# Attention probabilities transposed in five chunks per eight heads in place of six, with narrower value tiles

### What does this kernel compute?

```python
# x (4, 2048, 512), ctx (4, 77, 512), bias (4, 16, 2048, 77); 16 heads of 32
qp = (layernorm(x) @ wq.T).reshape(B, N, H, D) / D ** 0.5
kp, vp = (ctx @ wk.T).reshape(B, -1, H, D), (ctx @ wv.T).reshape(B, -1, H, D)
attn = softmax(einsum('bnhd,bmhd->bhnm', qp, kp) + bias, axis=-1)
x = x + einsum('bhnm,bmhd->bnhd', attn, vp).reshape(B, N, C) @ wp.T + proj_b
h = gelu(block_quant(layernorm(x)) @ block_quant(w_fc).T + b_fc)
x = x + block_quant(h) @ block_quant(w_proj).T + b_proj
```

### Which lines change?

A chunk is now cut from the 616 columns of eight heads and not from the 308 of four: five chunks of 124 rows in place of twice three of 103. In each half, chunks 0 and 1 lie in the first four heads, chunks 2, 3 and 4 need all eight. Chunks 0 to 4 touch 2, 3, 2, 3 and 2 heads, and a chunk multiplies the columns of these heads alone (66 or 99 in place of 132); only the first of the five starts the accumulation in the PSUM bank of its half. The last chunk begins four rows early (492), and its first four rows of `vals` stay zero. The pieces of (head, key) rows that SyncE copies into `vals` become 12 in place of 6, each for two halves in place of four groups.

```diff
--- before.py
+++ after.py
@@ -44,13 +44,18 @@
     HG = P // HD
     G = HEADS // HG
     GK = HG * KEYS
+    HH = HEADS // 2
     SC = HEADS * KEYS
-    HH = HEADS // 2
-    NPT = -(-GK // P)
-    PR = -(-GK // NPT)
-    STARTS = [min(c * PR, GK - PR) for c in range(NPT)]
+    HK = HH * KEYS
+    NPT = -(-HK // P)
+    PR = -(-HK // NPT)
+    STARTS = [min(c * PR, HK - PR) for c in range(NPT)]
+    PIECES = [[c for c in range(NPT) if (STARTS[c] + PR > GK) == bool(part)] for part in range(2)]
     VD = HD + 1
     GV = HG * VD
+    FIRST_HEAD = [STARTS[c] // KEYS for c in range(NPT)]
+    HEADS_IN = [(STARTS[c] + PR - 1) // KEYS - FIRST_HEAD[c] + 1 for c in range(NPT)]
+    HV = max(HEADS_IN)
     TILES = S // P
     QT = 4
     NB, XB = F // BLOCK, D // BLOCK
@@ -83,10 +88,10 @@
         wpj_t = sb("wpj_t", [P, FC, D], BF16)
         keys_hi = sb("keys_hi", [P, G, GK], F32R)
         keys_lo = sb("keys_lo", [P, G, GK], F32R)
-        pairs = sb("pairs", [P, G * NPT * (GV + P)], F32)
-
-        vals = pairs[:, 0:G * NPT * GV].rearrange("p (g c n) -> p g c n", g=G, c=NPT)
-        prob_t = pairs[:, G * NPT * GV:].rearrange("p (g n) -> p g n", g=G)
+        pairs = sb("pairs", [P, 2 * NPT * (HV * VD + P)], F32)
+
+        vals = pairs[:, 0:2 * NPT * HV * VD].rearrange("p (f c n) -> p f c n", f=2, c=NPT)
+        prob_t = pairs[:, 2 * NPT * HV * VD:].rearrange("p (f c n) -> p f c n", f=2, c=NPT)
         x_all = sb("x_all", [P, TILES, D], F32)
         projb_all = sb("projb_all", [P, D], F32)
 
@@ -219,7 +224,7 @@
             while i < STARTS[c] + PR:
                 h, k = divmod(i, KEYS)
                 n = min(KEYS - k, STARTS[c] + PR - i)
-                runs.append((c, i - STARTS[c], k, n, h))
+                runs.append((c, i - STARTS[c], k, n, h, h - FIRST_HEAD[c]))
                 i += n
 
         block = stack.enter_context(nc.Block())
@@ -253,9 +258,9 @@
 
                 sp.wait_ge(v_rows_ready, 1)
                 sp.wait_ge(zeroed, 7)
-                for c, r, k, n, h in runs:
-                    src = v_rows[k:k + n].rearrange("k (g h) v -> k g h v", h=HG)[:, :, h, :]
-                    sp.dma_start(vals[r:r + n, :, c, h * VD:(h + 1) * VD], src).then_inc(vals_placed, 16)
+                for c, r, k, n, h, slot in runs:
+                    src = v_rows[k:k + n].rearrange("k (f h) v -> k f h v", h=HH)[:, :, h, :]
+                    sp.dma_start(vals[r:r + n, :, c, slot * VD:(slot + 1) * VD], src).then_inc(vals_placed, 16)
 
             for t in range(QT):
                 load_x(t)
@@ -426,7 +431,9 @@
                 if g == 0:
                     at_least(act, av_done, 2 * t)
                 act.wait_ge(t2_done, G * t + g + 1)
-                nc.scalar.copy(prob_t[0:PR, g, :], bank[TP_BANKS[g % 2]][0:PR, 0:NPT * P]).then_inc(prob_t_ready, 1)
+                pieces = PIECES[g % 2]
+                nc.scalar.copy(prob_t[0:PR, g // 2, pieces[0]:pieces[-1] + 1, :].rearrange("p c n -> p (c n)"),
+                               bank[TP_BANKS[g % 2]][0:PR, 0:len(pieces) * P]).then_inc(prob_t_ready, 1)
 
             def evacuate_o(t):
                 act.wait_ge(to_done, t + 1)
@@ -901,9 +908,9 @@
                     at_least(pe, o_lo_ready, t)
                 else:
                     pe.wait_ge(prob_t_ready, G * t + g - 1)
-                for c in range(NPT):
-                    first = g * GK + STARTS[c]
-                    last = nc.tensor.transpose(bank[TP_BANKS[g % 2]][0:PR, c * P:(c + 1) * P],
+                for i, c in enumerate(PIECES[g % 2]):
+                    first = g // 2 * HK + STARTS[c]
+                    last = nc.tensor.transpose(bank[TP_BANKS[g % 2]][0:PR, i * P:(i + 1) * P],
                                                prob[:, t % 2, first:first + PR], ident[:])
                 last.then_inc(t2_done, 1)
 
@@ -911,10 +918,12 @@
                 if g == 0:
                     at_least(pe, o_ready, t)
                 pe.wait_ge(prob_t_ready, G * t + g + 1)
-                dst = bank[AV_BANK + g // 2][:, g % 2 * GV:(g % 2 + 1) * GV]
-                for c in range(NPT):
-                    last = nc.tensor.matmul(dst, prob_t[0:PR, g, c * P:(c + 1) * P], vals[0:PR, g, c, :],
-                                            start=c == 0, stop=c == NPT - 1)
+                for c in PIECES[g % 2]:
+                    heads = slice(FIRST_HEAD[c] * VD, (FIRST_HEAD[c] + HEADS_IN[c]) * VD)
+
+                    last = nc.tensor.matmul(bank[AV_BANK + g // 2][:, heads], prob_t[0:PR, g // 2, c, :],
+                                            vals[0:PR, g // 2, c, 0:HEADS_IN[c] * VD],
+                                            start=c == 0, stop=c == NPT - 1, skip_group_check=True)
                 if g % 2:
                     last.then_inc(av_done, 1)
```

### What does the profiler show before the change?

How to read it: one execution, slowest core, us unless ns; L and a number is a source line. 1 busy time by engine, 2 the same in 40 slices (tenths; PEclk the granted TensorE clock), 3 DMA queues, 4 the chain that set the end, 5 groups by cost and what they waited for, 6 DMA issues and landing times.

```text
span 224.8 us, 4441 instructions; the slowest of 8 cores (219.8 to 224.8 us)
## 1 busy us (share of the span) xinstructions
PE 194.6 (87%) x1263; PEld 146.1 (65%) x1272; DVE 183.1 (81%) x280; ACT 127.8 (57%) x274; POOL 162.8 (72%) x142
## 2 busy tenths in 40 slices
PE   5479999988999999999999879999668787876774
PEld 5469757877889888898999569654324353442431
DVE  2597558898628678898989698999999999999951
ACT  0070524989566367879888874265454645446430
POOL 2473000997959789899999197968979898987760
PEclk9855699999999999999999996999999999999999
DMA  5999996347070436445104100000000101011012
GB/s 122 265 323 332 301 283 191 66 139 265 3 277 25 172 130 197 173 154 212 55 1 124 67 0 3 0 0 1 1 16 34 48 0 51 0 47 47 3 53 88
DMA packets 11055, 24.00 MB, mean 107 GB/s; under 512 B 2456, under 2 KB 3480, under 8 KB 10392
## 3 DMA queue, kind: packets, MB, share of 16 engines
q1 hardware_dynamic: 11032, 23.72, 32.8%
HBM read 21.46 MB, written 2.10 MB: 105 GB/s over the span
## 4 chain that ended last, share of the span: by engine, by line
PE 50%; DVE 22%; issue 10%; DMA 5%; ACT 5%; POOL 5%; DVEq 1%; SPq 1%; ACTq 0%; POOLq 0%
PE psum L916 7%; PE psum L966 5%; DVE ham L696 4%; PE psum L984 4%; DVE hid L691 3%; PE psum L1000 3%; PE psum L906 3%; DMA hid<-w_proj 3%; PE psum L871 3%; PE psum L874 3%; PE psum L931 3%; PE psum L878 3%; DMA x_all<-x 3%; PE psum L932 3%; PE psum L937 2%
## 5 line engine op out<-in xcount | busy, mean ns | idle before, releaser
L313 POOL TENSOR_TENSOR hid<-hid,hmag 128x2048 f32<-128x2048 f32 x8 | 29.2, 3647 | 23.7 <-DVE hmag L652 23.7
L422 ACT ACTIVATE prob<-prob,nmx 128x77 f32<-128x77 f32 x128 | 34.7, 358 | 2.1 <-DVE nmx L613 2.1
L984 PE MATMUL psum<-wpj_t,prob 128*128 128x512 bf16 x127 | 29.8, 379 | 5.5 <-ACT prob L471 5.4
L316 POOL TENSOR_TENSOR hq<-hid,hmag 128x2048 bf16<-128x2048 f32 x8 | 29.2, 3648 | 1.1
L389 POOL TENSOR_TENSOR hq<-hid,hmag 128x512 bf16<-128x512 f32 x24 | 27.5, 1170 | 3.4 <-DVE hid L713 3.4
L966 PE MATMUL psum<-wfc_t,xn 128*128 128x512 bf16 x120 | 28.7, 379 | 1.0 <-ACT xn L460 0.6
L916 PE MATMUL psum<-pairs 103*128 103x132 f32 x192 | 25.4, 280 | 2.5 <-ACT pairs L429 1.8
L916 PEld LDWEIGHTS psum<-pairs 103*128 103x128 f32 x192 | 23.1, 190 | 3.9 <-issue 3.6
L466 ACT ACTIVATE hid<-hid 128x512 f32<-128x512 f32 x24 | 15.0, 630 | 18.2 <-DVE hid L691 18.0
L984 PEld LDWEIGHTS psum<-wpj_t,prob 128*128 128x128 bf16 x128 | 11.7, 97 | 19.1 <-issue 7.3
L471 ACT COPY prob<-psum 128x1024 bf16<-128x1024 bf16 x16 | 16.1, 1010 | 12.3 <-PE psum L975 12.3
(11 more groups left out here) (103 smaller groups left out, 473.3 us busy)
## 6 DMA issues: line engine op xcount, KB each, us to landing
bias_in<-bias SPq DMA_DIRECT2D x8, 616.0 KB, 7.6
hid<-w_fc SPq DMA_DIRECT2D x4, 1024.0 KB, 11.4
hid<-w_proj SPq DMA_DIRECT2D x4, 1024.0 KB, 6.0
x_all<-x SPq DMA_DIRECT2D x8, 256.0 KB, 7.4
out<-x_all SPq DMA_DIRECT2D x8, 256.0 KB, 2.0
wfc_t<-wk SPq DMA_DIRECT2D x1, 1024.0 KB, 9.2
wpj_t<-wq SPq DMA_DIRECT2D x2, 512.0 KB, 11.1
wfc_t<-wv SPq DMA_DIRECT2D x1, 1024.0 KB, 12.7
```

What stands on the lines that cost most here:

```text
L313: nc.gpsimd.tensor_tensor(w, w, magic, ALU.add).then_inc(wchunk_sum, 1)
L316: nc.gpsimd.tensor_tensor(by_block(hq[:, c % 2, :], NB), w, magic, ALU.subtract).then_inc(wchunk_q, 1)
L422: last = nc.scalar.activation(part, part, ACT.Exp, bias=nmx[:, t % 2, h:h + 1])
L984: last = nc.tensor.matmul(bank[D_BANKS[t % 2]], hq_t[:, t % 2, c, :], wpj_t[:, c, :], start=c == 0, stop=c == FC - 1)
```

### What were the times without the change?

| | before |
|---|---|
| time, median of 3 (us) | 226.75 (226.55 to 227.3) |
| profiled execution, span of the slowest core (us) | 224.8 |
| spans of the eight cores (us) | 219.8 to 224.8 |
| TensorE busy / weight loads | 194.6 (87%) / 146.1 (65%) |
| VectorE busy | 183.1 (81%) |
| GpSimd busy | 162.8 (72%) |
| ScalarE busy | 127.8 (57%) |

### Faster or slower?

The edit cost 1.2% of the run time.

The kernel after takes 229.12 us (228.56 to 230.17) against 226.75 us: slower by 2.4 us between the medians, ratio 1.0125 (95% interval 1.0096 to 1.0154). Every ratio here is taken over the executions in the faster of the chip's two states alone and so differs a little from that of the medians.

The account below looks back on a forecast made before the run. Attention was taken as bound by an almost never idle TensorE, with the weight-chunk load loop close behind. Of 6.5 us saved in eight tiles, 1.6 + 2.2 = 3.8 us arrives, placing costs nothing: 223.0 us, range 220.8 to 225.8.

Parts of the forecast that it names:

- Twelve issues end about when the first product is ready and cost nothing: Placing of values before the attention products: twelve issues end about when the first product is ready, costing nothing.
- The estimate of 4 us more: SyncE's placing of values: going from six issues in 5.42 us to twelve was estimated to take 4 us more.
- The strongest way to the other side is 3 us from the twelve issues, 228 us: Twelve issues delay first product and loads behind by 3 us, load loop keeps it, savings swallowed: 228 us; slower 0.07.
- A product costs at least 105 ns, set by its weight load: TensorE's attention products: narrower columns don't shrink them below an estimated full-clock floor of 105 ns, set by weight load.
- 3.8 us of 6.5 arrive: Eight attention tiles save 6.5 us on TensorE; 1.6 + 2.2 = 3.8 us reaches the feed-forward tiles, which keep it.
- the prediction counted 1.6: Tiles 0 and 1 hand on their whole 1.6 us, since the chunks quantized next wait for TensorE's work.
- nothing is gained (18.32 and 18.33 us), as forecast: Tiles 2 and 3: VectorE waits for weight chunk loads, so their 1.6 us is mostly lost.
- the prediction counted 2.2: Tiles 4 to 7 have slack against the load loop: 2.2 us of their 3.2 us arrives.

### Why was the prediction wrong?

**The main cause.** The kernel got slower because the values of the products are in place too late, and the larger part of that comes from the order of twelve small copies. The change cut the (head, key) rows into twelve pieces, and the second of them has 47 rows. Behind it, on four of eight cores, the third issue took 2.46 to 6.28 us instead of 0.90 us, while the first loads were still in flight (DMA share 0.92 to 1.04 on core 1 from 28 to 36 us). TensorE waited 2.9 to 6.7 us for the values, and, having been idle, ran tile 0 at half clock (granted 0.50, 238 ns for a product that takes 109 ns at full clock). On the slowest core the wait was 2.9 us, 1.7 us more than on an undisturbed one, and GpSimd began its third weight chunk 4.7 us later (70.20 against 65.49 us), though it had begun the first at the same time (38.85 and 38.90 us). With the pieces of 47, 17, 34 and 43 rows moved back, everything else as in the change, no issue took over 1.08 us and the kernel took 226.25 us against 229.12 us; with these four in front it took 230.07 us. With half of the pieces left out, the wait was gone and the time 226.07 us. That the order decides is shown by these times; the long issue needs loads in flight and a piece that few engines carry in front of it. That it is a full queue which holds SyncE is argued and not shown.

**"Twelve issues end about when the first product is ready and cost nothing": this step failed.** This is the step that turned a gain into a loss. The estimate of 4 us more was near what an undisturbed core shows (10.27 us in place of 5.42 us). Two things were missed. The last copy lands 2.2 us after its issue begins, 1.3 us after the issue ends, so even an undisturbed core waits 1.2 us; the old kernel with its six copies cut into twelve, and no issue over 1.34 us, waited 1.4 us and took 227.37 us, 0.4% more. And an issue is not a fixed price: the six in 5.42 us were those of one core, which began at 33.9 us, while cores 5 and 7 of the same trace began at 29.5 and 29.3 us, with the DMA engines above 90% busy, and needed 7.12 and 7.25 us for the same six: the fourth issue, right behind a piece of 51 rows, took 2.01 and 2.09 us. Those two cores announced the long issue, and the estimate left them out.

The page "DMA: Bandwidth & Descriptors" of the Trainium skill, section "Why a DMA increments its semaphore by 16 and not by 1", says that a transfer runs on the largest number of engines, at most 16, that divides its slowest dimension. By it 77 rows use eleven engines and 30 rows fifteen, but 47, 43 and 17 rows one and 34 rows two, so that all 94 copies of the 47-row piece (47 rows in each half) would queue behind the loads on one engine. The trace agrees: the 86 small packets of the 43-row piece start one after another for 0.90 us, where the 154 of a 77-row piece take 0.24 us, and the effect of the order fits (226.25 against 230.07 us).

**"The strongest way to the other side is 3 us from the twelve issues, 228 us": right in kind.** It named the piece that failed and nearly the time, 228 against 229.12 us, but with a chance of 0.07, and without the long issue or the half clock; that the size came near is luck. It also supposed that the delay works through the loads behind the issues. It does not: the old kernel with six more copies behind the six of the values, so that the next bias load started at 45.3 to 46.5 us, took 226.39 us, ratio 0.9998.

**"A product costs at least 105 ns, set by its weight load": right in size.** The new products take 105 to 109 ns each with 66 or 99 columns (four in 0.42 us, sixteen in 1.74 us). In the old kernel, two products in three cut to 66 columns still started 112 ns apart, and its time stayed within 0.5 us. So it is not the columns; that it is the weight load no run here varied. The page "TensorE: Matmul & The Clock Gate" of the Trainium skill, section "LDWEIGHTS (loading the stationary operand)", gives the columns of the load divided by 1.2 in ns, so 107 ns for 128; the measured 105 to 109 ns agree. So the part of the change that reads best, a chunk multiplying only its own heads, brings nothing, and all that TensorE saves is four products and two transposes a tile.

**"3.8 us of 6.5 arrive": this step failed too; 0.8 us arrived.** This is the changed kernel with half of the copies left out, 226.07 us and no wait for values, against 226.7 us of before (ratio 0.9965, 0.3 to 1.3 us). So even with the placing free of cost the time lies above the forecast range, which ended at 225.8 us. On its profiled core the sum of the tiles can be followed by the starts of GpSimd's work on the weight chunks (start us, us):

```profile
39.59 3.65 POOL L321 TENSOR_TENSOR hid<-hid,hmag 128x2048 f32<-128x2048 f32 x1 [16.77 <-DVE hmag L662]
...
66.02 3.65 POOL L321 TENSOR_TENSOR hid<-hid,hmag 128x2048 f32<-128x2048 f32 x1 [2.15 <-DVE hmag L662]
...
84.35 3.65 POOL L321 TENSOR_TENSOR hid<-hid,hmag 128x2048 f32<-128x2048 f32 x1 [0.57 <-DVE hmag L662]
...
114.74 3.64 POOL L321 TENSOR_TENSOR hid<-hid,hmag 128x2048 f32<-128x2048 f32 x1 [0.20 <-DVE hmag L662]
```

The same lines of the kernel before:

```profile
39.09 3.65 POOL L313 TENSOR_TENSOR hid<-hid,hmag 128x2048 f32<-128x2048 f32 x1 [16.73 <-DVE hmag L652]
...
66.05 3.65 POOL L313 TENSOR_TENSOR hid<-hid,hmag 128x2048 f32<-128x2048 f32 x1 [2.36 <-DVE hmag L652]
...
84.37 3.65 POOL L313 TENSOR_TENSOR hid<-hid,hmag 128x2048 f32<-128x2048 f32 x1 [0.56 <-DVE hmag L652]
...
114.98 3.65 POOL L313 TENSOR_TENSOR hid<-hid,hmag 128x2048 f32<-128x2048 f32 x1 [0.20 <-DVE hmag L652]
```

From chunk 0 to chunk 2 the gain is 0.5 us (26.96 to 26.43 us), where the prediction counted 1.6: TensorE is busy 1.0 us less there and idle 0.5 us more (2.6 in place of 2.1 us), as it reaches its transposes earlier and waits there for ScalarE, 0.98 us in tile 1, which before was 0.56 us. The rest of the 1.6 us was not traced. From chunk 2 to chunk 4 nothing is gained (18.32 and 18.33 us), as forecast. From chunk 4 to chunk 7 it is 0.2 us (30.61 to 30.39 us), where the prediction counted 2.2 for the four tiles from there on: GpSimd itself is busy for 28.8 of those 30.6 us, which leaves at most 1.8 us. The prediction counted the slack of chunks against TensorE's use of them and took it as room. It overlooked that the GpSimd work stands in one order: behind chunk 7 stands the quantized x of the first feed-forward tile, and TensorE waits for that. The chain of the same kernel, and TensorE's new wait:

```profile
114.74 3.65 POOL hid L321
...
118.53 3.64 POOL hq L324
...
123.43 1.06 POOL xn L344
...
124.63 0.40 PE psum L971 x4
...
PE psum L971 <- POOL xn L344: 0.8, 1, 0.8
```

Between 95 and 125 us the chain of before runs through TensorE; with TensorE faster it runs through ScalarE and VectorE and, from 114.7 to 124.5 us, through GpSimd. A TensorE that looked nearly always busy had in tiles 4 to 7 a GpSimd beside it that waited only 0.2 to 0.6 us before each chunk. This is read from the two traces; no run made GpSimd faster to see the rest arrive.

**The sum.** Products and transposes -0.8 us; the twelve issues +0.4 us by the changed kernel in its better order (ratio to before 0.9982, against 0.9965 with half of them left out), or +0.9 us by the old kernel with twelve; long issue and half clock +2.9 us (229.12 - 226.25). That makes +2.5 or +3.0 us, measured +2.4 us; the first two are each uncertain by some 0.5 us.

### What carries over to other kernels?

When a change makes more, smaller copies, look at every core's issue times and not only at the slowest core's, ask what is still in the queue when they start, and add the landing of the last one; give the copies row counts with a large divisor up to 16, or put the others last. A long issue was in the old kernel and its variants too (2.0 to 5.1 us behind 51 rows) and cost nothing there, because its six copies had some 4 us in hand (landed at 40.6 us, first needed at 45.3 us on one core): before spending such slack, ask what it absorbs. Before narrowing a matmul, see how far apart narrower ones with weights of the same size start: here 66 columns took as long as 132, and only the count of products paid. Before counting a gain on the busiest engine, measure the idle time of the next one over the same tiles: as long as its work stays as it is, no more can arrive.

### What did the runs show of the hardware?

The order of twelve copies from SBUF to SBUF, 1,232 rows of 132 bytes in all, moved a kernel of 227 us by 3.8 us. One issue of a small copy took SyncE from 0.64 to 6.28 us, and every issue of these copies that took 2 us or more stood behind a piece whose rows (47, 17 or 51) have no divisor from 4 to 16. Alone on the DMA engines, 86 packets of 132 bytes of a 43-row piece took 0.90 us, one every 10.6 ns, and 154 of a 77-row piece 0.24 us. In the two kernels with the long issue, waits of TensorE of 1.1 to 2.0 us for the values left its clock at full speed (granted 1.00), while waits of 2.7 us and more were followed by stretches at half clock, and this made a delay of 1.7 us (core 5 against core 0 of the kernel after) into one of 4.8 us in the span.
